# A decoder block on one core: first norms by batch, and an earlier fetch for the out-projection

## The diff under test

The first norms go batch by batch. Batch 0 is loaded by feature tile, and only its chain (mean, squares, two roots made of Ln and Exp(-0.5 u), scale, split) stands ahead of the first job. The reciprocals on DVE go. The middle product (`normalise`) moves to POOL. The statistics of batches 1 to 3 are placed among the six first jobs, which are now written out in order on every engine; their scaling and splitting (`scale_x`, `split_hi`, `split_lo`) and two of the `normalise` calls are placed within the recurrence. The first barrier goes. The first x tile is copied from SBUF to SBUF (`copy_x0`), and the tiles of `in_w` are reordered.

Within the last three recurrence steps the out-projection weights are loaded and split (high part on ACT, low part on POOL, where it was DVE), and in the last step the first two of 16 chunks are loaded. The steps of the second rmsnorm of batches 0 and 1 change places among the chunks: its matmul from chunk 4b+8 to 4b+6, its ACT steps from 4b+6, +9, +10 to 4b+8, +11, +13, its DVE steps from 4b+10, +11 to 4b+12, +13. `res` is loaded batch by batch.

```diff
 # SP
-            for b in range(B):
-                sp.wait_ge(normed, b + 1)
-                sp.dma_start(res_d[:, :, cols(b)], res[:, :, cols(b)]).then_inc(res_stored, 16)
-            sp.wait_ge(res_stored, 16 * B)
-            phase_end(sp, 1)
+            def load_out_weights():
+                sp.wait_ge(job_done, IN_TILES * B)
+                for c in range(OCH):
+                    part = slice(OCT * c, OCT * (c + 1))
+                    sp.dma_start(owraw[:, part, :], t["out_w"][:, part, :]).then_inc(ow_loaded, 16)
+            def load_first_chunks():
...
+                load_chunk(0)
+                load_chunk(1)
             store_w(0)
             store_w(1)
-            for g in range(-2, STEPS):
+            store_hat(0)
+            store_w(2)
+            copy_x0()
+            load_pack_dt(0)
+            spill(B0)
+            spill(X0)
+            load_pack_v(0)
+            load_b(0)
+            store_w(3)
...
+            for g in range(STEPS):
+                if g == STEPS - 3:
+                    load_out_weights()
+                if g == STEPS - 1:
+                    load_first_chunks()
 # ACT
+            def root_1(b):
+                r1, u = ln_rows[b]
...
+                act.activation(r1, ps[:, VAR_BANK[b], :], ACT.Ln, bias=eps_col[:, 0:1]).then_inc(ln_log, 1)
+                act.wait_ge(ln_log, 2 * b + 1)
+                act.activation(r1, r1, ACT.Exp, scale=-0.5).then_inc(ln_r1, 1)
+            squares(0)
+            w_high(0)
+            w_high(1)
+            root_1(0)
...
+            root_2(0)
...
+            for f in range(FT):
+                split_hi(0, f)
+            w_high(2)
+            take(0)
+            squares(1)
+            take(1)
+            soften(0)
+            root_1(1)
+            take(2)
...
                 for c in range(NST):
-                    if g >= 0:
-                        decay(g, c)
+                    decay(g, c)
+                    for b in (1, 2, 3):
+                        if g == CT * b - 5 and c % 4 == 1:
+                            split_hi(b, c // 4)
+                    if g == STEPS - 3 and c >= 8 and c % 2 == 1:
+                        out_weights_high((c - 8) // 2)
 # POOL
+                    read_out(g, c)
+                    if g in (2, 4) and c % 4 == 3:
+                        normalise(1 + g // 2, c // 4)
+                    if g in (STEPS - 3, STEPS - 2) and c in (12, 14):
+                        out_weights_low(2 * (g - STEPS + 3) + (c - 12) // 2)
 # DVE
+                    scan(g, c)
+                    for b in (1, 2, 3):
+                        if g == CT * b - 6 and c % 4 == 1:
+                            scale_x(b, c // 4)
+                        if g == CT * b - 5 and c % 4 == 2:
+                            split_lo(b, c // 4)
 # PE
-            squares_mean(0)
-            squares_mean(1)
-            phase_end(pe, 1)
+            pe.wait_ge(mean_loaded, 16)
+            column_mean(0)
+            variance(0)
+            column_mean(1)
+            project_whole(0)
+            project_whole(1)
+            pe.wait_ge(dwlo_ready, 1)
+            dt_project(0)
...
+            project_whole(5)
+            pe.wait_ge(sel_ready, 1)
+            pe.wait_ge(ln_centred, FT * B)
+            pe.wait_ge(ln_u, 3)
+            spread_v(0)
...
                 for b in range(2):
-                    if m == OCH * b + 8:
+                    if m == OCH * b + 6:
                         rms_var(b)
```

More of the change, by code:

```diff
@@ L79, in build @@
     res = place("res", [P, FT, T], F32, 0)
[L80 to L83, removed]
+    XH0, XL0, FREE0 = 32768, 65536, 98304
+    xh = [place(f"xh{b}", [P, FT, S], F32R, XH0 + 8192 * b) for b in range(B)]
+    xl = [place(f"xl{b}", [P, FT, S], F32R, XL0 + 8192 * b) for b in range(B)]
+    xhr = [place(f"xhr{b}", [P, FT, S], F32, XH0 + 8192 * b) for b in range(B)]
+    xlr = [place(f"xlr{b}", [P, FT, S], F32, XL0 + 8192 * b) for b in range(B)]
     mean_w = place("mean_w", [P, P], F32, (top - base - 3072) // 32 * 32)
@@ L95, in build @@
     round_col = place("round_col", [P, 1], F32, after())
[L98 to L101, removed]
+    NORM_END = FREE0 + 57344
     wraw = place("wraw", [P, 2, FT, P], F32, NORM_END)
@@ L118, in build @@
     dt_t = place("dt_t", [P, S], F32, after())
+    row_r = place("row_r", [P, S], F32, after())
+    row_u = place("row_u", [P, S], F32, after())
     assert after() <= top - base - 3072
@@ L126, in build @@
     read = place("read", [P, RRING, S], F32, 16384)
-    drive = place("drive", [P, DRING, S], F32, FREE0)
+    y_t = place("y_t", [P, 2, S], F32, FREE0)
+    drive = place("drive", [P, DRING, S], F32, after())
     state = place("state", [P, SRING, S], F32, after())
@@ L145, in post @@
         return place(name, shape, dt, at)
[L147 to L151, removed]
+    R1 = FREE0
     ghi = [post(f"ghi{s}", [P, 1024], F32R, R1 + 8192 * s) for s in range(WRING)]
@@ L199, in build @@
     owlo = post("owlo", [P, CT, D], F32R, XL0 + 16384)
-    ring = [R1 + 24576 + 12288 * s for s in range(CHUNKS)]
+    ring = [R1 + at for at in (53248, 65536, 28672, 40960)]
     uraw = [post(f"uraw{s}", [P, OCT, S], F32, ring[s]) for s in range(CHUNKS)]
@@ L229, in build @@
         x_loaded = [sem(f"x_loaded{b}") for b in range(B)]
[L231 to L240, removed]
+        mean_loaded = sem("mean_loaded")
+        x0_loaded = [sem(f"x0_loaded{f}") for f in range(FT)]
+        ln_mean = sem("ln_mean")
+        ln_centred = sem("ln_centred")
+        ln_squared = sem("ln_squared")
+        ln_var = sem("ln_var")
+        ln_log = sem("ln_log")
+        ln_r1 = sem("ln_r1")
+        ln_half = sem("ln_half")
+        ln_u = sem("ln_u")
+        ln_r2 = sem("ln_r2")
+        ln_r12 = sem("ln_r12")
+        ln_hat = sem("ln_hat")
+        ln_scaled = sem("ln_scaled")
+        ln_hi = sem("ln_hi")
+        ln_lo = sem("ln_lo")
         res_stored = sem("res_stored")
@@ L286, in build @@
         y_stored = [sem(f"y_stored{s}") for s in range(2)]
-        res_loaded = sem("res_loaded")
-        ow_loaded = [sem(f"ow_loaded{c}") for c in range(OCH)]
+        res_loaded = [sem(f"res_loaded{b}") for b in range(B)]
+        ow_loaded = sem("ow_loaded")
         owhi_ready = sem("owhi_ready")
@@ L501, in load_pack, with load_pack_v, load_halves, copy_x0 @@
                     sp.wait_ge(dtb_ready, NST * (q - 1))
+                load_halves(dpack[s], dh, dh_ready, dl, dl_ready, q)
+            def load_pack_v(q):
+                s = q % 2
+                if q >= 2:
                     sp.wait_ge(vb_ready, NST * (q - 1))
[L503 to L514, removed]
+                load_halves(vpack[s], vh, vh_ready, vl, vl_ready, q)
+            def load_halves(pack, hi, hi_done, lo, lo_done, q):
+                loaded = pack_loaded[q % 2]
+                sp.wait_ge(hi_done, q + 1)
+                sp.dma_start(pack[0][0:64, :].bitcast(F32), hi[0:64, :].bitcast(F32)).then_inc(loaded, 16)
+                sp.dma_start(pack[1][64:P, :].bitcast(F32), hi[64:P, :].bitcast(F32)).then_inc(loaded, 16)
+                sp.wait_ge(lo_done, q + 1)
+                sp.dma_start(pack[0][64:P, :].bitcast(F32), lo[0:64, :].bitcast(F32)).then_inc(loaded, 16)
+                sp.dma_start(pack[1][0:64, :].bitcast(F32), lo[64:P, :].bitcast(F32)).then_inc(loaded, 16)
+            def copy_x0():
+                sp.wait_ge(job_taken, taken_count(X0))
+                for e_ in range(4):
+                    sp.dma_start(x_t[e_:P:4, 0, :], ev[0:32, X0 % 3, :]).then_inc(x_t_loaded[0], 16)
+            def store_hat(b):
+                sp.wait_ge(ln_hat, FT * (b + 1))
+                sp.dma_start(res_d[:, :, cols(b)], hat(b)).then_inc(res_stored, 16)
             def load_x(q):
@@ L540, in store_y, with load_chunk @@
                   .then_inc(y_stored[q % 2], 16)
+            def load_chunk(m):
+                b, c = divmod(m, OCH)
+                part = slice(OCT * c, OCT * (c + 1))
+                if m == OCH * (B - 1):
+                    for y in range(2):
+                        sp.wait_ge(y_stored[y], 16 * STEPS // 2)
+                if m >= CHUNKS:
+                    if c == OCH - 1:
+                        sp.wait_ge(outp_ready, FT * b)
+                    else:
+                        sp.wait_ge(op_done, (OCH - 1) * (b - 1) + c + 1)
+                for dst, src in ((zraw, z_d), (uraw, y_d)):
+                    sp.dma_start(dst[m % CHUNKS][:, :, :],
+                                 src[part, :, cols(b)].rearrange("i p t -> p i t"))\
+                      .then_inc(yz_loaded[m % CHUNKS], 16)
@@ new lines, in load_out_weights @@
+            def load_out_weights():
+                sp.wait_ge(job_done, IN_TILES * B)
+                for c in range(OCH):
+                    part = slice(OCT * c, OCT * (c + 1))
+                    sp.dma_start(owraw[:, part, :], t["out_w"][:, part, :]).then_inc(ow_loaded, 16)
+            def load_first_chunks():
```

(236 more changed lines are left out.)

204 lines of the change are left out of this document (89 added, 115 removed).

## What the kernel has to compute

```python
def _L0_attn_ref(hidden_states, ...):              # 4 batches x 512 steps x 512 features
    res = hidden_states
    h = _rmsnorm(hidden_states, rms1_w)            # needs rsqrt(mean(h*h) + 1e-5)
    h = res + _mamba(h, ...)
    res = h
    hn = _rmsnorm(h, rms2_w)
    mlp = jax.nn.silu(hn @ gate_w.T) * (hn @ up_w.T) @ down_w.T
    return res + mlp
def _mamba(x, ...):
    zxbcdt = x @ in_proj_w.T                       # 21 tiles of 128 output features
    z, xv, Bm, Cm, dt_in = ...
    dt = softplus(dt_in @ dt_proj_w.T + dt_proj_b)
    # recurrence over the 512 steps: h = exp(dt*A) * h + dt*x*B ;  y = sum_n C_n * h_n
    y = (ys + D_skip * x_full) * silu(z)
    return y @ out_proj_w.T
x = x + _L0_attn_ref(_layernorm(x), ...)           # layernorm, then its rmsnorm
x = x + _L0_xattn_ref(_layernorm(x), ...)
x = x + _L0_ffn_ref(_layernorm(x), ...)
```

## Where the time went without the edit

| | |
|---|---|
| median of 3 runs | 2953.04 us (2950.15 to 2955.85) |
| profiled execution: its own time / its span | 2957.49 us / 2955.6 us |
| busy share PE, DVE, ACT, POOL | 90%, 73%, 39%, 41% |
| chain that ended last, by engine | PE 71%, DVE 10%, ACT 8%, issue 5%, POOL 3%, DMA 2% |
| scan on DVE (L1255), 512 of 128x512 | 1208 ns each |
| drive product on DVE (L1246), 512 of 128x512 | 664 ns each |
| read product on POOL (L1058), 512 of 128x512 | 1293 ns each |
| last product of the recurrence on DVE starts | 1112.68 us |
| first matmul of the out-projection starts | 1141.69 us |

### One profiled run, no edit

One profiled execution on the slowest core, in us unless ns is written; L12 is line 12 of the kernel. 1 busy time (PEld: TensorE's weight loads), 2 busy tenths in 40 slices (PEclk: granted clock), 3 DMA queues, 4 the chain that ended last, 5 costly groups with the idle time before them and its releaser, 6 DMA issues.

```text
span 2955.6 us, 32384 instructions
## 1 busy us (share of the span) xinstructions
PE 2665.8 (90%) x11120; PEld 1892.8 (64%) x11128; DVE 2147.2 (73%) x2711; ACT 1157.1 (39%) x1665; POOL 1217.0 (41%) x816
## 2 busy tenths in 40 slices
PE   6388898889888885699999999999989999999999
PEld 2244344444344424588888877887877788888887
DVE  5499999999999994544346667776867875555553
ACT  3355555555555543432225444343333332222221
POOL 0088898889888870101000104222412422222221
PEclk9699898889899867899999999999999999999999
DMA  3455465464556316412121111212111111111111
GB/s 139 157 170 160 133 178 157 110 201 137 135 164 173 109 50 246 135 44 78 43 72 43 62 39 41 66 43 60 48 42 38 47 46 50 51 48 45 51 50 65
DMA packets 152212, 275.34 MB, mean 93 GB/s; under 512 B 27248, under 2 KB 27760, under 8 KB 151536
## 3 DMA queue, kind: packets, MB, share of 16 engines
q1 hardware_dynamic: 152048, 273.27, 31.1%
HBM read 178.27 MB, written 61.34 MB: 81 GB/s over the span
## 4 chain that ended last, share of the span: by engine, by line
PE 71%; DVE 10%; ACT 8%; issue 5%; POOL 3%; DMA 2%; SPq 1%; DVEq 0%; POOLq 0%; ACTq 0%
PE ps L1596 19%; PE ps L1597 18%; PE ps L1598 18%; PE ps L1636 8%; ACT ps L791 5%; PE ps L1646 4%; DVE state L1255 4%; POOL read L1058 2%; DVE rs L1172 1%; PE ps L1574 1%; DMA vpack<-vl 1%; PE ps L1763 1%; PE ps L1737 1%; PE ps L1707 1%; DMA owraw<-in_out_w 0%
## 5 line engine op out<-in xcount | busy, mean ns | idle before, releaser
L1058 POOL TENSOR_TENSOR read<-state,c_t 128x512 f32<-128x512 f32 x512 | 655.5, 1293 | 142.2 <-DVE state L1255 116.7
L1255 DVE TENSOR_TENSOR_SCAN state<-ps,drive 128x512 f32<-128x512 f32 x512 | 618.4, 1208 | 13.5 <-ACT ps L791 12.4
L1596 PE MATMUL ps<-xh,ghi 128*128 128x512 f32 x1536 | 607.9, 396 | 0.8 <-issue 0.8
L1598 PE MATMUL ps<-xh,glo 128*128 128x512 f32 x1536 | 598.8, 390 | 0.0
L1597 PE MATMUL ps<-xl,ghi 128*128 128x512 f32 x1536 | 598.5, 390 | 0.0
L1105 POOL TENSOR_TENSOR wdeq<-packed,scales 128x1024 f32<-128x1024 f16 x96 | 260.3, 2712 | 798.6 <-DVE packed L1374 798.6
L791 ACT ACTIVATE ps<-ps,a_exp 128x512 f32<-128x512 f32 x512 | 338.9, 662 | 469.0 <-PE ps L1636 467.7
L1541 DVE TENSOR_TENSOR act_o<-act_o,ps 128x512 f32<-128x512 f32 x192 | 131.7, 686 | 313.1 <-PE ps L1598 298.2
L1246 DVE TENSOR_TENSOR drive<-ps,b_t 128x512 f32<-128x512 f32 x512 | 339.8, 664 | 22.6 <-PE ps L1636 22.2
L1636 PE MATMUL ps<-dpack,sel 128*128 128x512 f32 x512 | 260.5, 509 | 104.4 <-DVE state L1255 103.4
L996 ACT ACTIVATE ahi<-act_o 128x512 fp32r<-128x512 f32 x192 | 121.5, 633 | 560.8 <-DVE act_o L1541 560.8
(11 more groups left out here) (177 smaller groups left out, 3792.9 us busy)
## 6 DMA issues: line engine op xcount, KB each, us to landing
whi<-w_d SPq DMA_DIRECT2D x63, 256.0 KB, 3.9
wlo<-w_d SPq DMA_DIRECT2D x63, 256.0 KB, 4.8
x_d<-ev SPq DMA_DIRECT2D x32, 256.0 KB, 3.3
x_t<-x_d SPq DMA_DIRECT2D x32, 256.0 KB, 4.8
b_d<-ev SPq DMA_DIRECT2D x32, 256.0 KB
b_t<-b_d SPq DMA_DIRECT2D x32, 256.0 KB, 4.1
c_d<-ev SPq DMA_DIRECT2D x32, 256.0 KB, 3.0
c_t<-c_d SPq DMA_DIRECT2D x32, 256.0 KB, 3.2
```

The costliest lines, as they stand in the source:

```text
L1058: pool.tensor_tensor(read[:, n % RRING, :], state[:, n % SRING, :], c_t[:, g % 2, :], ALU.mult).then_inc(read_ready, 1)
L1255: dve.tensor_tensor_scan(state[:, n % SRING, :], ps[:, n % 2, :], drive[:, n % DRING, :], 0.0, ALU.mult, ALU.add)\
L1596: pe.matmul(out_, w_h, x_h, start=(start and k == 0), stop=False)
L1598: last = pe.matmul(out_, w_l, x_h, start=False, stop=(stop and k == n - 1))
```

## Timing with the edit

New time over old: 0.9735, so faster.

The changed kernel takes 2875.53 us (median, 2872.91 to 2876.74) against 2953.70 us beside it: a ratio of 0.9735, 95% interval 0.9723 to 0.9747. The profiled execution took 2876.27 us, its span is 2874.5 us, 81.1 us less than the 2955.6 us of before; by the medians it is 78.2 us less. TensorE's busy time fell by 14.1 us (2665.8 us before), so the other 67.0 us are time in which it stood.

A forecast was written before the change was run, and what follows sets the result against it. The prediction took DVE as the recurrence's limit (523 of 540 us busy) and a serial chain as holding the start. Its terms, -70 + 20 - 21 - 12 = -83 us, gave likeliest 2870 us, 8 in 10 between 2835 and 2908.

The forecast's parts named there:

- 70 us less at the start: Start, up to the first spread: it comes near 74 us instead of 143.5 us, about 70 us less.
- 20 us more in the recurrence: Recurrence: 15 us for scales and splits on DVE and 5 us allowed for POOL's work, together 20 us more.
- 21 us less between the last scan and the out-projection: End of the recurrence: TensorE's 29.1 us wait for the first chunk's low part shrinks to about 8 us, 21 us less.
- 12 us less within the out-projection: Out-projection: four waits of 24 us go, but the matmul after chunk 6 waits for squares and POOL's sum; 12 us less.
- the first job near 22 us: Start: with only one batch's norms ahead and no reciprocal, the first job begins near 22 us instead of 99.
- 52 us between it and the first spread: Start: the six jobs share ACT, DVE and one DMA queue with other batches' statistics, growing from 44 to about 52 us.
- What lands on DVE there adds to the time: Recurrence: DVE is its limit, 523 of 540 us busy, so work put on DVE there lengthens it.
- the step that put 15 us on DVE: Recurrence: 12 scales of 0.685 us and 12 splits of about 0.55 us on DVE add 15 us.
- the 5 us: Recurrence: allowance for eight products of 1.29 us and four weight splits of about twice that on POOL.
- the rings of states: Recurrence: the rings of states absorb most of POOL's added products and weight splits, leaving 5 us allowed.
- The strongest way to the other side: Recurrence and start: 36 insertions cost 1.9 us each, 68 us; first spread held until 125 us; about 2975 us; slower: chance 0.03.

## Afterwards

### Why the prediction was right, and where a step of it was not

The forecast was 2870 us, between 2835 and 2908, from four terms: 70 us less at the start, 20 us more in the recurrence, 21 us less between the last scan and the out-projection, 12 us less within the out-projection. The kernel took 2875.5 us, 78.2 us less by the medians and 81.1 us less by the profiles. In the profiles the four terms came to -68.0, +20.9, -22.9 and -18.0 us, with +4.8 and +2.1 us behind them that the sum did not hold.

**The main cause.** The kernel is faster because its first scan starts at 78.0 us and no longer at 146.0 us: 68.0 us, out of 81.1 us in all, in a stretch in which nothing of the recurrence can run. Three runs take it apart. The old kernel with the roots made of Ln and Exp, and no reciprocals, starts its first scan at 123.9 us: 22.1 us. The new one with a barrier put back ahead of the first job starts it at 81.8 us and takes 2878.7 us: 3.8 us for the barrier. What is left, some 42 us, goes to the order by batch together with the finer tiles, the new order of the loads, the product on POOL and the copy of the first x tile within SBUF. The new kernel with all four batches' norms ahead of the first job again, and all these other parts kept, starts its first scan at 139.6 us and takes 2913.3 us. So without the order by batch the other parts brought nothing there: that the order is needed is shown. How much of the 42 us is its own is not, as that run's order was not the best possible and no run moved the other parts one by one.

**The start, step by step.** The prediction put the first job near 22 us and 52 us between it and the first spread, at 74 us. They came at 25.2, 48.2 and 73.4 us: two small errors that cancelled, which is luck. That the stretch of the six jobs takes longer than the 44.5 us of before was right in kind: SP's issue of 17 DMAs in one queue (42.7 to 57.3 us) and the last batch's statistics (63 to 74 us) lie on the chain now.

**The recurrence.** "What lands on DVE there adds to the time" was right, and the step that put 15 us on DVE was too low: it is 18.4 us. Without the 12 scales and 12 splits the recurrence fell from 982.9 to 964.5 us and the time by 20.0 us, to 2855.6 us. For the rest the prediction allowed 5 us; it came to 2.5 us against the recurrence of before, and the eight products alone to 5.4 us against the run with all norms ahead of the first job, while two kernels with the same recurrence code differ by 2.1 us in it. So the runs do not decide on the 5 us. That the sum of 20 us fits 20.9 us so closely is in part luck. The prediction took the durations of these operations from the old first stage, where POOL was nearly idle: 0.685 and 0.55 us. The 0.55 us is a quarter of one operation on 128x2048; a split of 128x512 alone takes 0.67 us. Beside POOL the scales took 1007 ns and the splits 994 ns on average. The changed kernel's DVE, by form, 79 to 1064 us (count, busy us, mean ns):

```profile
L1319 DVE TENSOR_TENSOR xl<-xlr,xh 128x512 fp32r<-128x512 f32 x12 | 11.9, 994 | 0.0
L1313 DVE SCALAR_TENSOR_TENSOR xlr<-xlr,rms,selraw 128x512 f32<-128x512 f32 x4 | 4.4, 1095 | 0.0
L1313 DVE SCALAR_TENSOR_TENSOR xlr<-xlr,rms,row_u 128x512 f32<-128x512 f32 x4 | 4.3, 1075 | 0.0
L1313 DVE SCALAR_TENSOR_TENSOR xlr<-xlr,rms,dwraw 128x512 f32<-128x512 f32 x4 | 3.4, 852 | 0.0
```

The trace of before held a warning that was not read: `wlo<-wraw,whi`, the same kind of split, took 0.64 us each in the first stage (the first line) and 994 ns on average in the recurrence (the second, by form, 146 to 1113 us):

```profile
97.63 1.28 DVE L1211 TENSOR_TENSOR wlo<-wraw,whi 128x512 fp32r<-128x512 f32 x2
...
L1211 DVE TENSOR_TENSOR wlo<-wraw,whi 128x512 fp32r<-128x512 f32 x13 | 12.9, 994 | 0.0
```

The eight products on POOL and its weight splits cost little, as the rings of states were said to allow: in the whole recurrence DVE waited 1.1 us for POOL's `read`, and the steps with four products alone or with weight splits are no longer than before. One step with four products stayed 1.6 us longer when its DVE work was gone.

**Between the last scan and the out-projection.** The prediction left 8 us of TensorE's 29.1 us wait, for a table load, the gating and a split, and got 6.2 us. The table load is not in them: ACT does it at 1060.96 us, while the recurrence's last output is still being summed, and then waits 4.66 us for the barrier. The prediction also gave the whole 21 us to weights and chunks being there, and that is only part of it: with the fetch put back behind the recurrence the kernel took 2888.5 us, 13.0 us more, and the gap from the last scan to the first matmul was 23.5 us, not the 33.7 us of before. The other 10 us go, by the two traces, to four loads of `res` that stood in the queue ahead of the first chunk and now stand behind it; no run moved them alone. The step left them out of the count. That the term came out is luck in that part.

**The out-projection.** The prediction had 24 us of waits go and some come back where the matmul behind chunk 6 waits for POOL's sum: 12 us less. The waits fell from 24.0 to 9.0 us, 8.4 us of them for that sum, and the stage by 18.0 us; the other 3.0 us are TensorE's own busy time, 98.7 us at a mean granted clock of 0.86 before and 95.7 us at 0.93 after (1 is the 2.4 GHz level, 0.5 the 1.2 GHz one). What the step missed is the other end: the later places leave the scaling and splitting of batch 1 to the last chunks, so that TensorE stands 5.7 us before its first MLP matmul, where it stood 0.8 us, and its granted clock in the first 19 us of the MLP is 0.92, where it was 1.00. Over all three stages the term is -11.1 us: close to the forecast because two misses cancel. With the norm's steps put back to their old places the kernel took 2885.3 us, 9.7 us more, with 24.9 us in five waits for a low part and 0.8 us ahead of the MLP: the places were the cause, and the earlier weights were not.

**The strongest way to the other side** was that each of 36 insertions costs the recurrence a whole state of 1.9 us, and that the queue's order holds the first spread until 125 us. The 24 on DVE cost 0.77 us each (18.4 / 24), the 12 on POOL 2.5 us together against the recurrence of before, and the first spread came at 73.4 us.

### What to carry to other kernels

Ahead of a long serial stage, put only what its first piece needs; the rest can go into the stage, at the price of the engine that limits it: here some 42 us at the start, for the order by batch and what came with it, stand against about 20 us in the recurrence. Take the duration of an operation that is moved from a stretch in which the same neighbours are busy. A placement that takes one wait away should be followed to the next hand-over, where it may leave another.

### What the runs showed of the hardware that was not expected

The 24 scales and splits on DVE, all with both large inputs in SBUF, took 0.66 to 1.67 us each in the recurrence for the same 128x512 elements. The rows say that this goes with what POOL is doing; no run took POOL's work away. The changed kernel's DVE and then its POOL, in order of time, 180 to 193 us:

```profile
182.33 1.53 DVE L1319 TENSOR_TENSOR xl<-xlr,xh 128x512 fp32r<-128x512 f32 x1
...
191.85 0.67 DVE L1319 TENSOR_TENSOR xl<-xlr,xh 128x512 fp32r<-128x512 f32 x1
```

```profile
182.03 1.28 POOL L1136 TENSOR_TENSOR dt_t<-sp_log,sp_pos 128x512 f32<-128x512 f32 x1
183.27 1.73 POOL L1172 TENSOR_TENSOR read<-state,c_t 128x512 f32<-128x512 f32 x1
...
190.30 1.29 POOL L1172 TENSOR_TENSOR read<-state,c_t 128x512 f32<-128x512 f32 x1 [0.42 <-DVE state L1358]
192.01 1.65 POOL L1172 TENSOR_TENSOR read<-state,c_t 128x512 f32<-128x512 f32 x1 [0.42 <-DVE state L1358]
```

The split at 182.33 us begins 0.30 us after a POOL product, takes 1.53 us and ends 0.55 us after that product's end (183.31 us). The one at 191.85 us finds POOL idle and takes 0.67 us, and POOL's next product, begun 0.16 us after it, takes 1.65 in place of 1.29 us. The Trainium skill, "SBUF — State Buffer", section "Who interferes with whom", says that a DVE instruction with two SBUF inputs contends with a GpSimd instruction that reads SBUF, that the port pair they share is an exclusive lock, and that the order of issue decides who blocks. These rows agree as to who is held up; the product at 192.01 us is 0.36 us longer, though 0.51 us of the split were left when it began. The Trainium skill also says there that a DVE instruction with at most one SBUF input does not contend, outside DVE's two-port modes; the scan, which reads its decay from PSUM, took 1.21 to 1.22 us in the same stretch, whatever POOL did, which agrees too.
